# Rope attention: a head's delayed values right behind the next head's two scores

## The diff under test

A new entry of the stage's settings, `values_early`, set by the rope attention alone. With it, TensorE issues `values` of head h - 1 in part 0 of the slot, behind the scores of head h (both tiles of scores are in part 0 here) and ahead of the first row scores, the projection and the second row scores. Without it, as in the other two attentions, they stay at the slot's end. No wait and no other engine's program is changed.

```diff
                 m, c = step - 1, step - 2
+                early = prepare.get("values_early", False)
+                before_this = on(c) and not (c == 0 and isinstance(h, int) and h == 0)
                 for part in range(2):
                     if on(c):
                         exp_scores(c, h, j, score_halves[part])
+                    if before_this and early and part == 0:
+                        values(*before(c, h), 1 - j)
                     if on(m):
                         max_scores(m, h, ring_use(m, h, half), group_halves[part])
                     if part == 0 and preparing(step):
                         prepare["tensor"](pe, step, i, j, HU * step + h, part_bank)
                     during("tensor_slot")(pe, step, h, part)
-                if on(c) and not (c == 0 and isinstance(h, int) and h == 0):
+                if before_this and not early:
                     values(*before(c, h), 1 - j)
...
-                       scores_first=True, scalar_late=scalar_late, vector_late=vector_late, gpsimd=gpsimd, sync=sync),
+                       scores_first=True, values_early=True, scalar_late=scalar_late, vector_late=vector_late, gpsimd=gpsimd, sync=sync),
```

## The program it belongs to

```python
q, k, v = proj(Wq, bq), proj(Wk, bk), proj(Wv, bv)      # 16 heads of 32
q, k = _apply_rope(q, sin, cos), _apply_rope(k, sin, cos)
scores = jnp.einsum('bhqd,bhkd->bhqk', q, k) * scale
cam = jnp.asarray((pos < start_budget) | (pos >= s - recent_budget))
scores = jnp.where(cam[None, None, None, :], scores, neg)
attn = jax.nn.softmax(scores, axis=-1)
out = jnp.einsum('bhqk,bhkd->bhqd', attn, v)
out = out.transpose(0, 2, 1, 3).reshape(b, s, HID)
return jnp.einsum('bsd,ed->bse', out, Wo) + bo
```

## Baseline

| what | value |
|---|---|
| median of 3 runs | 2821.28 us (2813.56 to 2831.44) |
| the profiled execution | 2818.83 us, its span 2817.0 us |
| busy over the whole span | PE 80%, PEld 42%, DVE 55%, ACT 34%, POOL 21% |
| rope attention, 1203 to 1525 us (322 us): busy | PE 244.7, DVE 233.5, ACT 173.2, POOL 145.0 us |
| its granted TensorE clock, by stretches of some 40 us | 0.67 to 0.85 |

### Profiler output for the unedited kernel

One profiled execution on the slowest core, in us unless ns is written; L12 is line 12 of the kernel. 1 busy time (PEld: TensorE's weight loads), 2 busy tenths in 40 slices (PEclk: granted clock), 3 DMA queues, 4 the chain that ended last, 5 costly groups with the idle time before them and its releaser, 6 DMA issues. The chain is left out here.

```text
span 2817.0 us, 44361 instructions
## 1 busy us (share of the span) xinstructions
PE 2245.8 (80%) x15813; PEld 1186.7 (42%) x15813; DVE 1563.3 (55%) x2836; ACT 945.8 (34%) x1801; POOL 586.2 (21%) x475
## 2 busy tenths in 40 slices
PE   4788877399803897677774878999999999999994
PEld 1455554145501443344442654444444444444441
DVE  4566676478667776567774453444444544444423
ACT  2365556246723454255553232211111111111110
POOL 2021353311204200344442230111111111111102
PEclk9799988579956998878876988999999999999997
DMA  4332341533034200011112202010101011000001
GB/s 97 109 95 74 88 136 43 133 70 69 2 150 140 85 0 1 26 57 47 54 55 86 110 1 90 0 45 0 45 0 45 0 45 37 8 0 0 0 0 60
DMA packets 113822, 147.96 MB, mean 53 GB/s; under 512 B 28048, under 2 KB 79376, under 8 KB 112144
## 3 DMA queue, kind: packets, MB, share of 16 engines
q1 hardware_dynamic: 101392, 125.08, 14.5%
q10 hardware_dynamic: 9216, 12.59, 1.6%
q0 software_dynamic: 3072, 8.41, 0.8%
HBM read 110.66 MB, written 35.05 MB: 52 GB/s over the span
## 5 line engine op out<-in xcount | busy, mean ns | idle before, releaser
L1045 PE MATMUL bank<-xt,w 128*128 x3072 | 692.4, 386 | 42.9 <-POOL w L2645 38.0
L1045 PEld LDWEIGHTS bank<-xt,w 128*128 128x128 f16 x3072 | 305.2, 99 | 420.7 <-issue 70.5
L2571 DVE SCALAR_TENSOR_TENSOR inner<-bank,gelu 128x512 f32<-128x512 f32 x128 | 88.5, 691 | 596.4 <-PE bank L1045 596.4
L2508 PE MATMUL bank<-w,inner_part 128*128 128x512 f16 x1536 | 342.0, 379 | 0.0
L878 ACT ACTIVATE p_exp<-bank 128x512 f32<-128x512 f32 (+4 forms) x512 | 272.1, 532 | 205.4 <-PE bank L777 100.5
L939 DVE TENSOR_REDUCE top<-bank 128x1 f32<-128x512 f32 (+5 forms) x512 | 262.8, 543 | 110.0 <-PE bank L812 103.2
L2538 ACT ACTIVATE gelu<-bank 128x512 f32<-128x512 f32 x128 | 76.4, 597 | 693.2 <-PE bank L1045 693.0
L1009 POOL TENSOR_TENSOR p_lo<-p_exp,p_hi 128x512 f16<-128x512 f32 (+1 forms) x160 | 192.4, 1202 | 535.4 <-ACT p_hi L878 462.3
L2645 POOL TENSOR_TENSOR w<-code,s_lo 128x768 f16 x56 | 100.3, 1813 | 846.8 <-DVE w L2615 846.8
L878 ACT ACTIVATE p_hi<-bank 128x512 f16<-128x512 f32 (+4 forms) x512 | 274.7, 537 | 0.0
L2508 PEld LDWEIGHTS bank<-w,inner_part 128*128 128x128 f16 x1536 | 150.3, 98 | 181.2
(11 more groups left out here) (242 smaller groups left out, 3684.4 us busy)
## 6 DMA issues: line engine op xcount, KB each, us to landing
q_stack<-qk_parts_hi SPq DMA_DIRECT2D x64, 128.0 KB, 2.4
qk_parts_hi<-qk_part SPq DMA_DIRECT2D x48, 128.0 KB, 1.9
qk_parts_lo<-qk_part SPq DMA_DIRECT2D x48, 128.0 KB, 1.8
raw<-in_x_t SPq DMA_DIRECT2D x16, 256.0 KB, 4.7
k_stack<-qk_parts_hi SPq DMA_DIRECT2D x32, 128.0 KB, 3.1
q_stack<-qk_parts_lo SPq DMA_DIRECT2D x32, 128.0 KB, 2.7
x<-in_x SPq DMA_DIRECT2D x4, 1024.0 KB, 7.3
raw<-in_ctx ACTq DMA_DIRECT2D x16, 256.0 KB, 2.9
```

Source lines behind the costliest of these rows:

```text
L1045: last = nc.tensor.matmul(out, lhs(a, c), rhs(b, c), start=(c == 0 and n == 0), stop=(c == chunks - 1 and n == 2 and not more))
L2508: last = nc.tensor.matmul(core.psum[4 + t][:], part[p][n][:, t * P:(t + 1) * P], w[j][n % 2][q][:, (4 + n // 2) * GROUP:(5 + n // 2) * GROUP],
L2571: nc.vector.scalar_tensor_tensor(inner[n % 2][:], core.psum[2 * (n % 2) + 1][:], H_SCALE / W_SCALE, gelu[n % 2][:], ALU.mult, ALU.mult).th ...
```

## Expected

The prediction took no single engine as the bound, but a handing to and fro between engines. Stalls of 19 us and 10 us, less some 5 us from earlier scores, gave +24 us: 2845 us, range 2816 to 2880.

## Timing with the edit

Change in run time: +0.56%.

| | before | after |
|---|---|---|
| median, 10 runs each | 2827.47 us (2813.56 to 2832.47) | 2840.46 us (2832.21 to 2848.36) |
| ratio, 95% interval | | 1.0056 (1.0039 to 1.0072) |
| span of the profiled execution | 2817.0 us | 2841.2 us |
| granted TensorE clock over the span | 0.886 | 0.878 |
| start of the first head's values to start of the last head's | 1216.57 to 1503.49: 286.9 us | 1219.62 to 1524.49: 304.9 us |

What follows compares the result with a forecast made beforehand.

Steps and rivals of the forecast that it cites:

- The slack of one slot goes: Second half of rope attention: one slot of slack hides VectorE's split (value matmuls wait only 2.7 us for p_lo); it goes.
- The stall, 0.70 us on a head: Before each head's values, TensorE stands 0.70 us: p_lo comes 1.31 us after the last row scores, two scores cover 0.61.
- the stall goes to the end in full, 19 us: On 18 of some 42 heads, where VectorE waits for row scores, TensorE sets the pace: 18/42 x 63 x 0.70 = 19 us.
- only 10 us for the heads on which VectorE is behind: On the other heads the following head's projection starts later, which VectorE pays in part: 10 us more.
- What the move saves is small: Scores come earlier by about 0.6 us, the time the values take; some 5 us saved in all.
- The rival: ScalarE's exponentials, 0.6 us earlier per head, set the pace on 23 of 42 heads: 21 us won, 2800 us; no chance of its own.
- 2845 us forecast, +24 us: Whole kernel: the stall's 19 us and 10 us, less some 5 us from earlier scores, +24 us net.

## Review

### Why the prediction was right in its direction and its range, and wrong in where the time goes

The main cause: the values of a head need the low half p_lo of its probabilities. In the old order TensorE came to them a slot later, when p_lo was ready; directly behind the next scores it stands and waits, 48.1 us in the stage instead of 7.6, and the projection behind the wait, which used to run while VectorE made that p_lo, starts only afterwards. With the values kept early but made independent of p_lo, the kernel took 1.0003 of the time before (0.9987 to 1.0019) instead of 1.0056. Part of the loss is the clock: in the first 68 us of the values (81 us after), the same matmuls kept TensorE busy 56.80 us at a granted clock of 0.75, against 52.68 us at 0.80 before and 50.37 us at 0.82 with the wait taken away. The forecast put nothing for it.

- **The slack of one slot goes, and TensorE stands before the values.** Right, and shown by taking the wait away in both orders: 2827.18 us early, 2827.0 us late. The order as such costs and brings nothing.
- **The stall, 0.70 us on a head, from one timeline of before (1.31 us from the last row scores to p_lo, less 0.61 us of scores).** Right for even heads in the early stretches, 0.79 us. Wrong for the heads that are 1 modulo four, where it was 2.46 to 3.68 us on ten of sixteen (0.51 us or less on the others): there VectorE is late, with the rest of the rotation, a normalisation, two maxima and the rotation's sum ahead of the p_lo. For another fourth it was mostly nothing, because TensorE had already waited for the same maxima in the transpose at the end of each four heads. The Trainium skill, TensorE: Matmul & The Clock Gate, section "The mechanism", says that matmuls start and end strictly in program order. The trace agrees: row scores whose bank VectorE had read by 1262.77 started at 1265.22, behind the waiting values.
- **The step that failed: where VectorE waits for row scores, the stall goes to the end in full, 19 us, and only 10 us for the heads on which VectorE is behind.** The stalls that the forecast passed on in full cost nothing, and those that it charged in part cost most. With the values early for even heads alone, TensorE waited 13.5 us for p_lo instead of 7.6 and the kernel took 0.9989 of the time before (0.9972 to 1.0005). Early for odd heads alone, with 36.8 us of waits, it took 1.0084 (1.0055 to 1.0113). What costs is the long wait for a VectorE that is behind, in the slot where a projection stands next: TensorE gives up the work that it could have done meanwhile, does it afterwards at the lower clock (the key projection in 2.00 us instead of 1.09), and VectorE then waits for it. These waits are the longest too; no run parts their length from what stands behind them.
- **"What the move saves is small", 5 us.** Too small. TensorE's other waits in the stage fell from 78.6 to 53.2 us (86.2 less 7.6; 101.3 less 48.1), and ScalarE's wait for scores from 47.6 to 36.2 us between 1205 and 1530 us. A sum of new stalls has to be set against old ones that they cover; 40.5 us of new waits became 18 us in the stage.
- **The rival, that ScalarE's earlier exponentials set the pace and win 21 us.** It did not come: even with no wait for p_lo the new order was no faster than the old.
- **2845 us forecast, +24 us.** Measured +13 us between the medians (2840.46 less 2827.47) and 0.56% by the ratio, some 16 us. That the total came near is in part luck: the stalls were sized too small (0.70 us instead of 2.46 to 3.68 us on the costly heads), so was the saving, with the opposite sign, and the forecast started from 2821.28 us, the median of three runs, where ten gave 2827.47.

What stays open: how the loss divides between the late projection and the lower clock that came with it, how much of it is owed to the length of the waits, and whether another order of VectorE's work would make early values pay. Moving VectorE's p_lo of odd heads ahead of its maxima did not: 1.0056 of the time before with early values, 1.0058 with late ones, because VectorE then waits for the exponentials and TensorE for the maxima.

### What to carry to other kernels

Before a consumer is moved forward in an in-order engine, look up when its last input is ready in every kind of slot, not in one, and what independent work stands behind it: a wait that holds such work back has another price than the profile's count of it. Here 5.9 us more of short waits, with only row scores behind them, cost nothing measurable, and 29 us more, nearly all long waits with a projection behind them, cost some 24 us (0.84%). In this kernel the delay of one slot between producer and consumer is what let a slow producer and a long independent product overlap.

### What the runs showed of the hardware

The granted clock followed the new waits. TensorE stood for 2.46 us while the granted clock was 1.00 (1262.11 to 1264.57); the work right behind it, from 1265.10 to 1268.30, ran at 0.50, the 1.2 GHz level, and the 12 matmuls of the key projection took 2.00 us instead of 1.09. In all of the first five places of this kind the projection took 2.00 to 2.01 us (before, 1.09 to 1.10 us), and with the wait taken away 1.09 us. These are single profiled executions of each kernel. The stretches show the sum: the same 569 matmuls took 52.68 us at a granted clock of 0.80 and 56.80 us at 0.75, and 344 others 37.20 us at 0.84 and 34.54 us at 0.90. So a wait can cost more than its own length in a stretch like this one, and a comparison of two stretches needs the clock beside the times.
